# The layer norm of a graph kernel's chunks: two wide VectorE operations in place of 28 ScalarE ones

## The diff under test

In "second" and "last" ScalarE keeps the square root of the variance. VectorE, behind the reciprocal and the shift, multiplies the whole chunk by the scale and adds the shift, each as one operation over 128 x 1792 elements; before, 28 ScalarE operations of 128 x 64 did both in one pass. VectorE now also waits for the store or scatter that frees the output buffer. The square root waits for the chunk before to be written.

```diff
-            def normalise(c, to, xs_tile, cols, used):
+            def root(c, cols):
                 if second and c < NCH:
                     act.wait_ge(next_ready, 3)
                     act.activation(out[:, c % 2, :, D], a_next[:, chunk(c)], ACT.Copy)
                 act.wait_ge(var_ready, c + 1)
+                need(act, out_ready, c)
                 act.activation(scale[:, 0:cols], var[:, 0:cols], ACT.Sqrt, bias=m.eps[:, 0:1], scale=1.0 / D).then_inc(rooted, 1)
-                act.wait_ge(scale_ready, c + 1)
-                if used > 0:
-                    act.wait_ge(kept[c % 2], used)
-                for j in range(cols):
-                    ins = act.activation(to[:, j, 0:D], xs_tile[:, j, :], ACT.Identity, bias=shift[:, j:j + 1], scale=scale[:, j:j + 1])
-                ins.then_inc(out_ready, 1)
...
-            def scales(c, cols):
+            def normalise(c, to, tile, cols, used):
                 vec.wait_ge(rooted, c + 1)
                 done.did(vec.reciprocal(scale[:, 0:cols], scale[:, 0:cols]))
                 vec.scalar_tensor_tensor(out=shift[:, 0:cols], in0=msum[:, 0:cols], scalar=-0.5, in1=scale[:, 0:cols],
                                          op0=ALU.mult, op1=ALU.mult).then_inc(scale_ready, 1)
+                vec.wait_ge(scale_ready, c + 1)
+                need(vec, kept[c % 2], used)
+                done.did(vec.tensor_tensor(to, tile, over_cols(scale[:, 0:cols], P, cols), ALU.mult))
+                vec.tensor_tensor(to, to, over_cols(shift[:, 0:cols], P, cols), ALU.add).then_inc(out_ready, 1)
...
                 if t >= 1 and not first:
-                    scales(t - 1, G)
+                    normalise(t - 1, out[:, (t - 1) % 2, :, 0:D], raw[:, :, :] if last else xs[:, :, :], G, KEPT * ((t - 1) // 2))
```

More of the change, by code:

```diff
@@ L1620, in _ @@
                 if t >= 1 and last:
-                    normalise(t - 1, out[:, (t - 1) % 2, :, :], raw if last else xs, G, KEPT * ((t - 1) // 2))
+                    root(t - 1, G)
                 if t < NCH:
@@ L1630, in _ @@
                 if t >= 1 and second:
-                    normalise(t - 1, out[:, (t - 1) % 2, :, :], xs, G, KEPT * ((t - 1) // 2))
+                    root(t - 1, G)
             act.wait_ge(turned, T * NCH + 1)
@@ L1637, in _ @@
             if not first:
-                normalise(NCH, fix_o, fix_raw if last else fix_xs, 1, 0)
+                root(NCH, 1)
         @block.vector
@@ L1760, in _ @@
                 statistics(NCH, fix_raw if last else fix_xs, 1)
-                scales(NCH, 1)
+                normalise(NCH, fix_o[:, :, 0:D], fix_raw[:, :, :] if last else fix_xs[:, :, :], 1, 0)
 def plan_by_src(nc, m):
```

## The computation

```python
edge_index = jnp.stack([src, dst])
x = _layernorm(x + _L0_gnn_ref(...))   # two mean aggregations, leaky relu, unit length
x = _layernorm(x + _L1_gnn_ref(...))   # cosine-weighted aggregation
x = _layernorm(x + _L2_gnn_ref(...))   # attention in 4 heads
x = _layernorm(x + _L3_gnn_ref(...))   # mean aggregation

def _layernorm(x, axis=-1, eps=1e-05):
    m = jnp.mean(x, axis=axis, keepdims=True)
    v = jnp.var(x, axis=axis, keepdims=True)
    return (x - m) / jnp.sqrt(v + eps)

# the mean aggregation of the last layer
src_feats = features[src]
neigh_sum = jax.ops.segment_sum(src_feats, dst, num_segments=num_nodes)
degree = jnp.clip(segment_sum(ones_like(dst), dst), 1.0)
combined = jnp.concatenate([features, neigh_sum / degree[:, None]], axis=-1)
return combined @ W + b
```

## Where the time went without the edit

| | |
|---|---|
| time, median of 3 runs | 6393.59 us (6376.59 to 6394.44) |
| profiled execution: its own time / span | 6370.82 us / 6368.7 us |
| busy, whole span | PE 37%, VectorE (DVE) 57%, ScalarE (ACT) 44%, GpSimd (POOL) 65% |
| stage "second", 1792 to 2600 us | DVE 496.10, ACT 411.81, POOL 399.81 us busy; granted clock 0.64 |
| stage "last", 5723 us to the end | DVE 247.59, ACT 191.25, POOL 399.01 us busy; granted clock 0.54 |
| scatters of "last" (L1505, 392) | 396.1 us busy, 1010 ns each |

### One profiled run, no edit

The page is one execution under the profiler, slowest core; times in us unless marked ns, Lnnn a source line. Parts: engine busy times, 40 slices in busy tenths (PEclk is TensorE's granted clock), DMA queues, the critical chain, the costliest instruction groups (busy, mean ns, idle before and its releaser), DMA issues. The chain is left out here.

```text
span 6368.7 us, 56122 instructions
## 1 busy us (share of the span) xinstructions
PE 2345.2 (37%) x13505; PEld 2036.2 (32%) x13505; DVE 3632.9 (57%) x11567; ACT 2789.8 (44%) x6771; POOL 4132.1 (65%) x3941
## 2 busy tenths in 40 slices
PE   2554554246635444034333441333100034433432
PEld 1444443224424433034333341333100033433432
DVE  4555556646636666277777777566555534444342
ACT  2343444147725555257656664222232145552332
POOL 5777777576577441377777731777477776654676
PEclk9777777667766666566666665666555566665555
DMA  3333333223335443233433332344222234444330
GB/s 84 104 107 108 104 111 104 85 79 109 98 104 137 122 135 102 71 98 118 128 118 112 110 118 90 89 100 96 88 89 89 77 98 134 130 126 105 77 82 27
DMA packets 579487, 646.84 MB, mean 102 GB/s; under 512 B 425815, under 2 KB 445915, under 8 KB 579154
## 3 DMA queue, kind: packets, MB, share of 16 engines
q1 hardware_dynamic: 453266, 523.72, 26.2%
q0 software_dynamic: 125888, 119.48, 8.4%
HBM read 314.94 MB, written 338.42 MB: 103 GB/s over the span
## 5 line engine op out<-in xcount | busy, mean ns | idle before, releaser
L2313 POOL DMA_INDIRECT x3t<-third_rows_x3f,gnn_b_first_to x392 | 436.4, 1113 | 200.3 <-issue 123.4
L1494 POOL DMA_INDIRECT second_rows<-h1n,gnn_a_src x392 | 396.0, 1010 | 249.3 <-issue 119.6
L1505 POOL DMA_INDIRECT out<-last_out,gnn_a_to x392 | 396.1, 1010 | 243.1 <-issue 121.2
L1330 POOL DMA_INDIRECT h1n<-spread_rows,gnn_a_to x392 | 403.8, 1030 | 206.9 <-issue 120.6
L1915 POOL DMA_INDIRECT cosine_rows<-x1t,gnn_b_from x392 | 417.6, 1065 | 153.9 <-issue 119.5
L2323 POOL DMA_INDIRECT xsrc<-third_rows_x3e,gnn_b_pos x392 | 392.4, 1001 | 189.4 <-issue 123.9
L1919 POOL DMA_INDIRECT cosine_rows<-x1a,gnn_b_dst x392 | 428.8, 1094 | 119.6 <-issue 119.6
L1499 POOL DMA_INDIRECT first_rows<-in_x,by_dst_a_dst x392 | 425.2, 1085 | 119.5 <-issue 119.5
L2150 POOL DMA_INDIRECT heads_rows<-x2t,gnn_b_next x392 | 409.5, 1045 | 132.9 <-issue 124.2
L1494 POOL DMA_INDIRECT first_rows<-in_x,gnn_a_src x392 | 410.8, 1048 | 119.4 <-issue 119.4
L834 PE MATMUL cosine_tl_ps_o<-gnn_wy,cosine_tl_tcp 128*125 128x128 f32 (+1 forms) x1192 | 233.5, 375 | 639.0 <-DVE cosine_tl_y L906 633.9
(11 more groups left out here) (527 smaller groups left out, 9634.8 us busy)
## 6 DMA issues: line engine op xcount, KB each, us to landing
first_nf_xt<-in_x SPq DMA_DIRECT2D x50, 500.0 KB
h1n<-first_nf_h1t SPq DMA_DIRECT2D x50, 500.0 KB
cosine_tl_xt<-x1t SPq DMA_DIRECT2D x50, 500.0 KB
x3t<-cosine_tl_x3t SPq DMA_DIRECT2D x50, 500.0 KB
third_rows_no_xt<-x3t SPq DMA_DIRECT2D x50, 500.0 KB
out<-third_rows_no_outt SPq DMA_DIRECT2D x50, 500.0 KB
spread_ns_xt<-in_x SPq DMA_DIRECT2D x31, 500.0 KB
x1t<-spread_ns_x1t SPq DMA_DIRECT2D x31, 500.0 KB
```

Source lines behind the costliest of these rows:

```text
L1330: pool.indirect_dma_start(out=m.h1n, out_offset=at(m.a_to[:, k:k + 1]), in_=rows[:, c % 3, j, :], in_offset=None, bounds_check=N - 1, oob_ ...
L1494: pool.indirect_dma_start(out=rows[:, h, j, 0:D], out_offset=None, in_=source_tables[0], in_offset=at(m.a_src[:, c * G + j:c * G + j + 1]) ...
L1505: pool.indirect_dma_start(out=source_tables[0], out_offset=at(m.a_to[:, c * G + j:c * G + j + 1]), in_=out[:, c % 2, j, :], in_offset=None ...
L2313: pool.indirect_dma_start(out=m.x3t, out_offset=at(m.b_first_to[:, k:k + 1]), in_=x3f[:, c % 2, j, :], in_offset=None, bounds_check=S + m. ...
```

## Expected

GpSimd's scatters, about 37 us a chunk, were to bound the last stage once the ring fell. Last stage -53 us, third gather about nothing net, 5 us less after its last chunk: -58, 54 kept, giving 6340 us, range 6312 to 6382.

## Measured

Faster: a run takes 0.70% less time than it did.

The kernel takes 6345.16 us (median of 5 runs, 6332.33 to 6356.96) where the kernel before takes 6393.59 us: a ratio of 0.9930, 95% interval 0.9912 to 0.9949. The two medians lie 48 us apart; the ratio weighs all timed executions of both kernels and is not the quotient of the medians (0.9924), and by it the gain is 45 us (33 to 56). The profiled execution took 6356.96 us (span 6354.8 us), the slowest of its five; that of before, 6370.82 us, was faster than every one of the five timed runs of before. So the two traces differ by only 14 us in all and have to be compared stage by stage.

What follows compares the result with a forecast made beforehand.

Steps and rivals of the forecast that it cites:

- the ring: Last stage: taking 9.4 us out drops the chunk ring from 42.8 to about 33 us, under GpSimd's 37 us.
- The term that failed: Last stage: scatters should not slow beside wide VectorE work; 53 us taken off, 48.0 us of it GpSimd's waits.
- Before the first scatter: Last stage, before GpSimd's first scatter: 9.4 - 4.2 = 5 us saved.
- The third gather: Stage "second": 59 us of added VectorE work against 58.0 us of removed waits; about 5 us less after the last chunk.
- The rival: Third gather's removed wait returns behind another, its 59 us stay; slower kernel, 6433 us; chance of slower 0.07.
- Its other half: Last stage, in the slower case: wide VectorE work stretches the scatters and leaves only 20 us of gain.

## Afterwards

### Why the prediction was nearly right, and which term was off

**The main cause.** In the last stage the chunks ran in a ring: each chunk's mean, projection, bias, statistics and layer norm came in turn, and ScalarE's 28 normalising operations, 9.4 us a chunk, stood ahead of the next chunk's copies. GpSimd's 392 scatters, 28 a chunk, were close behind that ring and waited 48.0 us for normalised chunks; after the change no scatter but the first waits for its chunk. From the first scatter to the last the stage became 23.7 us shorter: 48.0 us of waits went, and 22.2 us of longer scatters and 2.1 us of pauses came. With the new layer norm in the last stage alone the kernel took 6364.0 us against 6389.2 (20 us less by the ratio, 12 to 28), and its last stage fell from 645.0 to 619.7 us, as with the whole change (619.1 and 620.9 us in two traces). This bears out the forecast that the ring would fall to about 33 us a chunk and GpSimd would bound the stage, so that only its waits could go: the first chunks after the change came every 28 to 33 us, the later ones, held by the scatters, every 38.8 us.

**The term that failed.** The prediction said that the scatters should not slow, because one gather beside a VectorE addition took its usual 0.95 us, and it booked a gain of 53 us in this stage. They did slow, and the stage gave 24 to 26 us. The two wide operations a chunk put 22 us on the scatters' busy time (396.1 to 418.3 us), nearly half of the 48.0. Three runs show the cause. With 28 short operations in place of the two wide ones the scatters were busy 399.3 us and the last stage took 603.4 us. Two more wide additions a chunk with both inputs in SBUF brought 445.3 us and 651.7 us; the same additions with one input in PSUM 416.6 us and 621.5 us. So a scatter that begins while a wide VectorE operation reads two SBUF inputs is held until that operation is over. What in the scatter is held, no run shows.

The one gather that the prediction read was no test of this. It had begun at 2114.65 us, 0.16 us before the addition at 2114.81, and an indirect DMA that has begun first isn't held. Nor does the shorter length of that addition (1.22 us) explain it. In the same stage of the same trace, eight gathers began inside an operation of that size with more than 0.14 us of it left; they took 1.33 to 1.49 us, and each ended 0.82 us after the operation:

```profile
1990.66 1.22 DVE L727 TENSOR_TENSOR second_ns_xs<-second_ns_xs,second_ns_rlen 125x1024 f32<-125x1024 f32 x1
1991.25 1.46 POOL L1494 DMA_INDIRECT second_rows<-h1n,gnn_a_src  x1 [0.30 <-issue]
```

The prediction also had a counter-example before it, a scatter that took longer beside the mean's multiplication, and left it to its rival.

The Trainium skill, in "SBUF — State Buffer", section "Who interferes with whom", says that a VectorE instruction with two SBUF inputs contends with a GpSimd instruction that reads SBUF, because its second input comes through the shared read interface. By that rule, these runs agree: 27 us more on the scatters with two SBUF inputs, none with one. The same section of the Trainium skill reports that `tensor_tensor` did not stall a DMA in its probe, and infers that writing descriptors does not need that interface; for the indirect DMAs here, whose offsets lie in SBUF, the measurement (2.55 us in place of 0.97) decides against carrying that over.

**Before the first scatter** 5 us were expected: 9.4 us of ScalarE's work against 4.2 us of VectorE's. From the shift to the first scatter passed 10.3 us before and 5.0 after, so the step came out. But the first scatter began 62.0 us into the stage before, and 60.0 to 61.5 us with the wide pair there, because TensorE took longer over the first chunk's projections: 12.7 us before at a mean granted clock of 0.72, 17.7 us in the first trace of the changed kernel at 0.50 (the lower level, 1.2 GHz), and 16.1 us at 0.56 in the traces of the last-stage change alone and of the whole change run again.

**The third gather** (the stage "second", in which GpSimd gathers rows and VectorE is in the ring itself). Expected were 59 us of added VectorE work against 58.0 us of waits that go, and 5 us less after the last chunk. The first part came out: the wait fell from 58.0 to 1.8 us, and the later chunks take 61.4 and 47.7 us before and after. After the last mean the stage is 8 to 9 us shorter: the last chunk's square no longer stands behind a normalisation and comes 2.9 us sooner, and its layer norm takes 4.1 in place of 9.4 us. With this part alone the kernel was 7 us faster (15 faster to 2 slower).

**The sum.** 25 us in the last stage and 9 us behind the third gather make 34 us. The two timings of the whole change gave, by their ratios, 45 us (33 to 56) and 41 us (31 to 51): 34 us is inside both, near their edges. The two parts timed alone add up to 27 us. What the timings hold beyond 34 us isn't settled: the same gather code took 833 to 854 us in six traces with how TensorE's clock fell in the early chunks, and a profile shows one execution only. So the mechanism was right in the wait that goes, the engine that comes next and the exchange in the third gather, and one term was mis-sized: 53 us booked in the last stage, 25 measured. That the forecast of 6340 us still came within 8 us of the medians (6345.2 and 6347.8 us) is in part luck, since some of these 28 us were made up by terms that it set too low or did not have.

The rival, slower at 6433 us by waits that come back in the third gather, did not happen: they went. Its other half, that wide VectorE work leaves only about 20 us of gain in the last stage, did.

### What to carry to other kernels

When GpSimd issues indirect DMAs back to back, count what VectorE does beside it: a wide operation with both inputs in SBUF holds up the DMA that begins while it runs. The same layer norm in 28 short operations took VectorE more time (5.6 us a chunk in place of 4.1) and the last stage was still 16 to 18 us shorter, because VectorE had the time and GpSimd did not; the medians were 6326.0 us against 6347.8 and 6345.2 us, with intervals of the ratios that overlap a little. Taking a wait from the engine that comes next in line gives at most that engine's own waits; price what the new work does to that engine, too. Read more than one meeting of the two in the trace, and see which of them began first: a DMA that had begun before the operation says nothing of one that begins inside it.

### What was not expected of the hardware

- Indirect DMAs on GpSimd beside wide VectorE operations (128 x 1792, f32, 2.02 us): 0.97 us alone, and as much when they had begun before the operation; up to 2.72 us when they began inside one with both inputs in SBUF, with the end 0.84 to 0.86 us after the operation's; 0.97 us inside one with an input in PSUM; and at most 1.08 us beside a row of 128 x 64 operations with two SBUF inputs. The VectorE operations kept their length in all of these. Why the short ones hold so little isn't shown.
- A `tensor_reduce` of 2.02 us over 128 x 1792 in the third gather, with its one input in SBUF, left the gathers beside it at their usual time as well (15 meetings before, 9 of them begun inside it, none over 0.03 us longer).
- The same 172 matmuls in a chunk of the third gather were busy from 26.6 to 36.6 us at mean granted clocks from 0.74 to 0.60, and traces of the same code in that stage differed by 20 us.
